# Scan decays in a PSUM bank, value products in one bank, and a buffer of its own for the output product

## What was changed

The decays go to PSUM bank 7, with one place instead of two, and ScalarE writes them one piece later, behind the saved state. All batches but the last put their value products into bank 6. The products begin at the fourth piece instead of the second (square) or third (triangular). In the first half of the scan GpSimd's product with the output factors goes to a buffer of its own, `hc`, so it no longer waits for the saved state; the wait stands ahead of the next input product instead. In the later half (`decay_places = 2`, `hc = hx`) the decays and the product stay where they were.

```diff
--- before.py
+++ after.py
@@ -405,7 +405,12 @@
 
 def shares(b):
 
-    return (4, 4, 4, 4, 4, 4, 8) if is_square(b) else (0, 4, 4, 4, 4, 8, 8)
+    return (0, 0, 8, 4, 4, 8, 8) if is_square(b) else (0, 0, 4, 4, 8, 8, 8)
+
+
+def value_bank(b):
+
+    return 7 if b == NB - 1 else 6
 
 
 def value_steps(U):
@@ -461,10 +466,10 @@
 
 def unit_decay(k, u):
     A, s = k.ac, k.sem
-    if u >= 2:
-        A.wait_ge(s("scanned"), u - 1)
+    if u >= k.decay_places:
+        A.wait_ge(s("scanned"), u + 1 - k.decay_places)
     for a in range(ET):
-        ins = A.activation(k.dc[:, u % 2, a, :], k.dl(u // NS)[:, a, :], ACT.Exp, scale=k.alog[:, a, u % NS:u % NS + 1])
+        ins = A.activation(k.dc[:, u % k.decay_places, a, :], k.dl(u // NS)[:, a, :], ACT.Exp, scale=k.alog[:, a, u % NS:u % NS + 1])
     ins.then_inc(s("decay"), 1)
 
 
@@ -485,7 +490,7 @@
         V.wait_ge(s("state"), u - NS + 1)
     for a in range(ET):
         h = k.hx[:, b, a, :]
-        ins = V.tensor_tensor_scan(h, k.dc[:, b, a, :], h, k.last[:, i, a:a + 1] if c else 0.0, ALU.mult, ALU.add)
+        ins = V.tensor_tensor_scan(h, k.dc[:, u % k.decay_places, a, :], h, k.last[:, i, a:a + 1] if c else 0.0, ALU.mult, ALU.add)
     ins.then_inc(s("scanned"), 1)
 
 
@@ -501,9 +506,9 @@
     y = k.ym(u // NS)
     G.wait_ge(s("scanned"), u + 1)
     G.wait_ge(s(f"row1{b}"), 16 * (u // 2 + 1))
-    G.tensor_tensor(k.hx[:, b, :, :], k.hx[:, b, :, :], bcast(k.bc[:, 1, b, :], 1, ET), ALU.mult).then_inc(s("h_c"), 1)
+    G.tensor_tensor(k.hc[:, b, :, :], k.hx[:, b, :, :], bcast(k.bc[:, 1, b, :], 1, ET), ALU.mult).then_inc(s("h_c"), 1)
     G.wait_ge(s("h_c"), u + 1)
-    G.tensor_tensor(y, y, k.hx[:, b, :, :], ALU.add).then_inc(s("y_sum"), 1)
+    G.tensor_tensor(y, y, k.hc[:, b, :, :], ALU.add).then_inc(s("y_sum"), 1)
 
 
 def fetch_tile(k, n):
@@ -660,8 +665,8 @@
         if steps[0] == 0:
             E.wait_ge(s("vb"), b + 1)
             E.wait_ge(s("prob_turned"), NTH * (b + 1))
-            if b >= 2:
-                E.wait_ge(s("oL"), b - 1)
+            if 0 < b < NB - 1:
+                E.wait_ge(s("oL"), b)
         for f in steps:
             c, i0 = f % 4, 0 if is_square(b) else f // 4
             if i0 == NTH - 1:
@@ -669,7 +674,7 @@
                 of = k.probT[x][:, o:o + WIN]
             else:
                 of = k.probT[x][:, 0:NTH * STRIDE[x]].rearrange("p (i n) -> p i n", i=NTH)[:, i0:NTH, WIN * f:WIN * (f + 1)]
-            mm = E.matmul(ps[WIN * c:WIN * (c + 1), 6 + x, WIN * i0:WIN * NTH], k.vb[:, x, NTH * c + f // 4, :], of, start=f < 4, stop=f >= HALF - 4,
+            mm = E.matmul(ps[WIN * c:WIN * (c + 1), value_bank(b), WIN * i0:WIN * NTH], k.vb[:, x, NTH * c + f // 4, :], of, start=f < 4, stop=f >= HALF - 4,
                           skip_group_check=True)
         if steps[-1] == HALF - 1:
             mm.then_inc(s("value_mm"), 1)
@@ -679,7 +684,7 @@
         E.wait_ge(s("ot"), b + 1)
         of = k.oT[:, b % 2, :].rearrange("p (i q v) -> p q i v", q=4, v=DV0)
         for q in range(4):
-            mm = E.matmul(ps[WIN * q:WIN * (q + 1), 6 + b % 2, 256:256 + DV0 * NTH], k.pick[:], of[:, q, :, :], start=True, stop=True, skip_group_check=True)
+            mm = E.matmul(ps[WIN * q:WIN * (q + 1), value_bank(b), 256:256 + DV0 * NTH], k.pick[:], of[:, q, :, :], start=True, stop=True, skip_group_check=True)
         mm.then_inc(s("pick_mm"), 1)
 
     queries(0, 0, ps[:, 5, :])
@@ -735,7 +740,7 @@
         V.wait_ge(s("value_mm"), b + 1)
         if b >= 2:
             V.wait_ge(s("pick_mm"), b - 1)
-        V.transpose(k.oT[:, b % 2, :], ps[:, 6 + b % 2, 0:WIN * NTH]).then_inc(s("ot"), 1)
+        V.transpose(k.oT[:, b % 2, :], ps[:, value_bank(b), 0:WIN * NTH]).then_inc(s("ot"), 1)
 
     def moments(i, src):
 
@@ -843,7 +848,7 @@
 
         to = k.oL1[:, b] if b < H0 else k.oL2[:, b - H0]
         A.wait_ge(s("pick_mm"), b + 1)
-        A.activation(to.rearrange("p i v -> p (i v)"), ps[:, 6 + b % 2, 256:256 + DV0 * NTH], ACT.Copy).then_inc(s("oL"), 1)
+        A.activation(to.rearrange("p i v -> p (i v)"), ps[:, value_bank(b), 256:256 + DV0 * NTH], ACT.Copy).then_inc(s("oL"), 1)
 
     def visit(what, i, z):
 
@@ -925,11 +930,13 @@
         j = step_of(U)
         if j is not None:
             branch(j)
+        elif U >= FIRST:
+            j = step_of(U - 1)
+            if scanned_in(j - 1) is not None:
+                unit_state(k, scanned_in(j - 1))
             if scanned_in(j) is not None:
                 A.wait_ge(s("half_pool"), at["pool"]["du"])
                 unit_decay(k, scanned_in(j))
-        elif U >= FIRST and scanned_in(step_of(U - 1) - 1) is not None:
-            unit_state(k, scanned_in(step_of(U - 1) - 1))
     weights(len(COMBINE) + 1, COMBINE_LAST, H0)
     gathered(NB - 2)
     gathered(NB - 1)
@@ -1051,7 +1058,6 @@
                 combine(n + 1, h0, h1, H0 + 2 * h1)
 
     def outputs(u):
-        G.wait_ge(s("state"), u + 1)
         unit_outputs(k, u)
         if u % NS == NS - 1:
             c = u // NS
@@ -1067,6 +1073,8 @@
         if j is not None:
             branch(j)
             if scanned_in(j) is not None:
+                if scanned_in(j) >= 2:
+                    G.wait_ge(s("state"), scanned_in(j) - 1)
                 unit_inputs(k, scanned_in(j))
             if scanned_in(j - 1) is not None:
                 outputs(scanned_in(j - 1))
@@ -1980,7 +1988,7 @@
             V.wait_ge(s("state"), u - NS + 1)
         for a in range(ET):
             h = k.hx[:, b, a, :]
-            ins = V.tensor_tensor_scan(h, k.dc[:, b, a, :], h, k.last[:, i, a:a + 1], ALU.mult, ALU.add)
+            ins = V.tensor_tensor_scan(h, k.dc[:, u % k.decay_places, a, :], h, k.last[:, i, a:a + 1], ALU.mult, ALU.add)
         ins.then_inc(s("scanned"), 1)
 
     heads_dve(k)
@@ -2241,7 +2249,8 @@
             k.mu, k.mz = (w[:].rearrange("p h d -> p (h d)")[:, 0:ET * TH].rearrange("p (a t) -> p a t", a=ET) for w in (k.wqT, k.wkT))
             k.mxp = wqk0[:].rearrange("p (a t) -> p a t", a=ET)
             k.hat, k.mxT = k.y0[:, 0, :].rearrange("p (t d) -> p t d", d=P), k.y0[:, 1, :]
-            k.dc, k.hx = (k.work[:, i, :].rearrange("p (b a t) -> p b a t", b=2, a=ET) for i in range(2))
+            k.decay_places, k.dc = 1, k.ps[:, 7, :].rearrange("p (b a t) -> p b a t", b=1, a=ET)
+            k.hx, k.hc = (k.work[:, i, :].rearrange("p (b a t) -> p b a t", b=2, a=ET) for i in range(2))
             k.dl, k.du, k.ym, k.zg = (piece_of(x) for x in (k.delta, k.mu, k.y0, k.mz))
             k.ev = {e: Events(names) for e, names in HALF_EVENTS.items()}
             opening_sp(k)
@@ -2290,7 +2299,9 @@
             k.nmxl, k.suml, k.recl = sb("nmxl", [P, 2, H], c=c), sb("suml", [P, H], c=c), sb("recl", [P, H], c=c)
             k.bnst, k.mv, k.rs = sb("bnst", [P, 4, 6], c=c), sb("mv", [P, 4, 2], c=c), sb("rs", [P, 4], c=c)
             k.dl, k.du, k.ym = (lambda c, x=x: x for x in (dl, du, ym))
+            k.decay_places = 2
             k.dc, k.hx = (k.acc[:, 8 * i:8 * i + 8, :].rearrange("p (b a t) d -> p b a (t d)", b=2, a=ET) for i in range(2))
+            k.hc = k.hx
             k.accf = k.wqk[0][:, 0:T].rearrange("p (t d) -> p t d", d=P)
             k.band32 = k.qT.rearrange("p (a j) n -> p a (j n)", a=2)
             transformer_sp(k)
```

## The program it belongs to

```python
# attention: x is (1, 2048, 128), 16 heads, value width 8
A = jnp.einsum('bhnd,bhmd->bhnm', q, k) / jnp.sqrt(128.0)
A = jax.nn.softmax(jnp.where(mask, A, -jnp.inf), axis=-1)
sa = jnp.einsum('bhnm,bhmd->bnhd', A, v)
...
# state-space block: 256 channels, 16 states
def step(h, inp):
    d_t, B_t, C_t, x_t = inp
    dA = jnp.exp(d_t[..., None] * A)
    dBx = d_t[..., None] * B_t[:, None, :] * x_t[..., None]
    h = h * dA + dBx
    y = jnp.sum(h * C_t[:, None, :], axis=-1)
    return (h, y)
```

## Baseline

| What | Before |
|---|---|
| time, median of 3 | 2651.05 us (2650.94 to 2651.4) |
| profiled execution, time / span | 2648.06 us / 2646.3 us |
| mean granted TensorE clock | 0.978 of full speed |
| TensorE matmul busy | 2376.9 us (90%) |
| VectorE busy | 2351.0 us (89%) |
| ScalarE busy | 1850.7 us (70%) |
| GpSimd busy | 1887.6 us (71%) |
| from 600 to 977 us: busy TensorE / VectorE / ScalarE / GpSimd | 292.1 / 373.4 / 213.0 / 298.9 us |

### Its profile

The page is one execution under the profiler, slowest core; times in us unless marked ns, Lnnn a source line. Parts: engine busy times, 40 slices in busy tenths (PEclk is TensorE's granted clock), DMA queues, the critical chain, the costliest instruction groups (busy, mean ns, idle before and its releaser), DMA issues. The chain is left out here.

```text
span 2646.3 us, 67497 instructions
## 1 busy us (share of the span) xinstructions
PE 2376.9 (90%) x26742; PEld 1412.5 (53%) x26742; DVE 2351.0 (89%) x2535; ACT 1850.7 (70%) x4093; POOL 1887.6 (71%) x1739
## 2 busy tenths in 40 slices
PE   7999999797877787989989999999999999999997
PEld 4444433333222234666656666666666666666665
DVE  6778879979999997899858899999998999899994
ACT  4666554555565554777768888888888888888884
POOL 2441242247877866777668899989998999899991
PEclk9999999999999998999989999999999999999999
DMA  3000000012222211120111112111211122111101
GB/s 106 9 10 10 9 7 9 23 19 46 49 50 52 49 33 35 52 57 14 46 49 32 36 30 64 40 30 38 64 44 26 36 66 41 25 35 37 31 22 39
DMA packets 171111, 97.22 MB, mean 37 GB/s; under 512 B 97155, under 2 KB 167791, under 8 KB 169263
## 3 DMA queue, kind: packets, MB, share of 16 engines
q1 hardware_dynamic: 170799, 92.91, 15.3%
HBM read 66.91 MB, written 7.08 MB: 28 GB/s over the span
## 5 line engine op out<-in xcount | busy, mean ns | idle before, releaser
L603 PE MATMUL ps<-xnT,qp 128*128 128x512 f32 (+3 forms) x1280 | 571.2, 565 | 28.8 <-ACT prob L828 28.1
L828 ACT ACTIVATE prob<-ps,mneg,shift 128x1024 f32<-128x1024 f32 (+7 forms) x384 | 366.0, 954 | 304.2 <-DVE mneg L723 302.2
L1901 DVE TENSOR_TENSOR area<-ps,tab 128x2048 f32<-128x2048 f32 x192 | 430.4, 2283 | 64.8 <-ACT area L1687 40.1
L723 DVE TENSOR_REDUCE mneg<-ps 128x1 f32<-128x1024 f32 (+7 forms) x384 | 339.4, 884 | 71.4 <-PE ps L603 70.9
L1418 PE MATMUL ps<-wqk,area 128*128 128x512 f32 x768 | 359.4, 610 | 28.4 <-DVE area L1967 23.7
L2088 POOL TENSOR_TENSOR area<-area,rn 128x1024 f32<-128x1024 f32 x192 | 370.5, 1950 | 7.5
L731 DVE STREAM_TRANSPOSE area<-prob 128x1024 f32<-128x1024 f32 (+7 forms) x384 | 350.8, 914 | 25.2 <-ACT prob L828 23.6
L1508 PEld LDWEIGHTS ps<-wvo,area 128*128 128x128 f32 x3072 | 352.1, 192 | 26.9 <-issue 20.9
L1508 PE MATMUL ps<-wvo,area 128*128 128x128 f32 x3072 | 358.8, 275 | 3.3 <-ACT area L1736 3.3
L603 PEld LDWEIGHTS ps<-xnT,qp 128*128 128x128 f32 x1280 | 221.4, 197 | 223.7 <-issue 170.2
L1729 ACT ACTIVATE ps<-ps,nmxl 128x64 f32<-128x64 f32 x1536 | 321.3, 343 | 5.7 <-DVE nmxl L1881 5.5
(11 more groups left out here) (273 smaller groups left out, 4366.3 us busy)
## 6 DMA issues: line engine op xcount, KB each, us to landing
xe<-bc_scratch SPq DMA_DIRECT2D x128, 128.0 KB, 3.7
area<-bc_scratch SPq DMA_DIRECT2D x128, 128.0 KB, 4.0
staged<-values_scratch SPq DMA_DIRECT2D x192, 32.0 KB, 1.9
wqk<-lwqk_dram SPq DMA_DIRECT2D x6, 1024.0 KB, 6.5
xp<-xc SPq DMA_DIRECT2D x96, 48.0 KB, 2.7
xc<-xs SPq DMA_DIRECT2D x96, 32.0 KB
wvT<-lwvT_dram SPq DMA_DIRECT2D x6, 512.0 KB, 7.8
wo<-lwo_dram SPq DMA_DIRECT2D x6, 512.0 KB, 10.0
```

What stands on the lines that cost most here:

```text
L603: mm = E.matmul(ps[:, r + o // 512, 0:w], k.qp[:, group % 2, i * P:(i + 1) * P], k.xnT[:, k0 + o:k0 + o + w], start=o // 512 != masked, st ...
L723: V.tensor_reduce(k.mneg[:, U:U + 1], of, X_AXIS, ALU.max, negate=True).then_inc(s("top"), 1)
L828: A.activation(k.prob[:, U % 2, 0:nk], ps[:, r:r + 2, :].rearrange("p a b -> p (a b)")[:, 0:nk], ACT.Exp, bias=k.mneg[:, U:U + 1], scale=k ...
L1901: V.tensor_tensor(k.rot[:, n % 2, w, :, :].rearrange("p c (h d) -> p c h d", d=DH), bcast(heads(what, n), 1, 2), bcast(k.tab[:, n % FRAME, ...
```

## Measured

The edit saved 2.3% of the run time.

The changed kernel takes 2589.22 us in the median (2583.2 to 2591.35, 4 runs); the kernel before took 2650.99 us (2644.24 to 2651.4, 4 runs, three of them those of the table of before). The ratio is 0.9769, with a 95% interval of 0.9746 to 0.9792, that is 55 to 67 us faster. The prediction was 2609 us with a range of 2596 to 2628: the direction is right, the gain is half as large again as forecast.

A forecast was written before the change was run, and what follows sets the result against it. The prediction took VectorE to bound the attention stage that carries 64 scan units. From 2651 us it took 56 us off for shorter scans and added 14 us for short waits, giving 2609 us, range 2596 to 2628.

The forecast's parts named there:

- VectorE bounds the stage: Attention stage with 64 scan units, 600 to 977 us: VectorE bounds it, busy 186.88 of 188 and 186.52 of 189 us.
- a scan with PSUM decays costs 0.70 us instead of 1.137 us, 56 us in all: 128 scans on VectorE beside attention: decays in PSUM take 128 x (1.137 - 0.70) us, about 56 us, off VectorE.
- a VectorE product with a PSUM operand: Rotary product, first operand in PSUM: stays within 2274 to 2293 ns over 192 instances, GpSimd mostly busy; scans expected likewise.
- the slow pair of scans: Attention stage timeline: two scans beside a GpSimd product took 2.67 us, against 1.37 us with GpSimd idle.
- 12 to 14 us of it are given back as short waits: Scan stage: GpSimd and TensorE come close to VectorE in triangular batches, so 12 to 14 us return as waits.
- GpSimd's wait for the state is worth nothing: Scan stage: GpSimd no longer waits for the saved state, but GpSimd does not bound the stage.
- the later writing of the decays by ScalarE costs nothing: Scan stage: ScalarE, busy 213 of 377 us, now writes decays behind the exponentials; no term in the sum.
- the later value products are worth zero, give or take 3 us: TensorE, almost full before 600 us: later value products move work without adding any; zero, give or take 3 us.
- The way to the slower side: PSUM scans still collide with GpSimd; one value bank makes TensorE wait 0.4 us in 47 batches: 2670 us; slower 0.04.

## Review

### Why the gain was larger than predicted

**The main cause.** In the kernel before, VectorE's scan read two SBUF tensors, and a scan that began while a GpSimd product was running stood still until the product was over: 85 of the 128 scans did so, and each ended 0.55 to 0.57 us after that product. VectorE bounds the stage in which the first 64 scan units run beside the attention, so that standing still was on the path that sets the end. With the decays in a PSUM bank VectorE's busy time for the 128 scans fell from 145.5 to 86.2 us and the stage, from the first scan's start to the last one's, from 375.3 to 317.9 us. With this one buffer put back into SBUF and all else as changed, the scans took 141.1 us, the stage 370.7 us and the kernel 2640.24 us instead of 2589.22 us; so the placement is 51 of the 62 us. With the decays in SBUF but GpSimd's products cut to a sixteenth, the scans took 96.3 us and the kernel 2598.9 us: it is the meeting with GpSimd that costs, not the reading of SBUF.

**That VectorE bounds the stage: right.** It was busy 373.4 of 377 us, and is busy 314.1 of 319.4 us now.

**That a scan with PSUM decays costs 0.70 us instead of 1.137 us, 56 us in all: right in kind, 3 us too small.** It costs 0.673 us of busy time, and the term is 59.3 us. The 1.137 us was busy time per scan, the 0.70 us the duration of a single one; two scans of a unit overlap by 0.08 us, so the two figures do not quite match. Some 4 us of the 59.3 came without PSUM: with the one place in SBUF the scans took 141.1 us, not 145.5. The forecast also leaned on a VectorE product with a PSUM operand whose 192 durations lie within 20 ns beside a busy GpSimd. That GpSimd was busy there its rows did not show; the trace does, 1385.4 of the 1643.6 us behind the start of the next stage. And the slow pair of scans that it read, 2.67 us, had met two GpSimd instructions and not one, the end of a value spread and then the product.

**That 12 to 14 us of it are given back as short waits: this step failed.** The stage gave up 57.4 of the 59.3 us that VectorE was relieved of, so 1.9 us were given back; VectorE's idle time in it rose from 3.6 to 5.3 us. I had taken engines that come close to VectorE in busy time for engines that would hold it up. GpSimd is now busy 281 of 319 us and TensorE 276, and neither does. Why they do not was not tried; the likely reason is that two places for the scan buffers and three pairs of score banks let them run ahead in the square batches. What was tried is whether GpSimd's new buffer prevented the give-back: with the output product in place again, and GpSimd again waiting for the saved state, the kernel took 2589.96 us, 0.7 us more, so it did not.

**How the 20 us between 2609 and 2589.2 us add up:** 12.1 us of give-back that did not come (14 less 1.9), 3.3 us more from the scans (59.3 less 56), 2.4 us before the first scan, which the forecast had put at nothing give or take 3, and 2 us left over. The stages behind the scans took 1637 to 1652 us from trace to trace with the same code, so the last 2 us are within that.

**That GpSimd's wait for the state is worth nothing: right,** within 2 us, by the same run. **That the later writing of the decays by ScalarE costs nothing: right;** with one place for the decays in SBUF and the late order, the value products and the output buffer as changed, the kernel took 2640.24 us; with the value products alone changed it took 2643.15 us.

**That the later value products are worth zero, give or take 3 us: at the edge.** With the value part alone changed the first scan started 2.8 us earlier and the next stage 3.5 us earlier; by the medians it was 7 us, with an interval of 2 to 12 us.

**The way to the slower side** (a PSUM operand does not keep a scan clear of GpSimd, and the one value bank makes TensorE wait for the copy out) did not come about: none of the 128 PSUM scans took over 751 ns, and the kernel with the value part alone changed was not slower.

### What to carry to other kernels

Look at the minimum and the maximum of a VectorE operation, not at its mean: where the minimum is far below the mean and the operation reads two SBUF tensors, lay the timeline of GpSimd beside it. If VectorE bounds that stretch and a PSUM bank is free, try one operand there; here that brought the scans down to about their number times the shortest duration. Before taking off part of such a gain for "the next engine is close", look at the idle time of the bounding engine: here it was 1% before, the next engine was busy 88% of the shorter stage, and nearly all of the gain arrived. A run that shortens GpSimd's instructions and leaves the operands where they are shows whether the meeting costs or the reading of SBUF.

### What the runs showed of the hardware

- A scan and a GpSimd product hold each other up, and VectorE loses more by it. In the kernel before, two scans that began at 909.27 us took 2.67 us, twice the time of two alone (1.37 us), and GpSimd's product that met them took 1.69 instead of about 1.28 us. The order was this: the first scan met the end of a value spread, which ended at 909.76 us, and took 1.03 us; the product waited for the rest of that scan; the second scan then waited for the whole product, and took 1.72 us. Over the stage VectorE's busy time fell by 59.3 us with the change and GpSimd's by 17.9 us (298.9 to 281.0).

```profile
907.86 1.90 POOL L948 TENSOR_TENSOR vb<-staged,own 128x1024 f32<-128x1024 f32 x1
```

```profile
L488 DVE TENSOR_TENSOR_SCAN area<-area,last x1: 1031/1031/1031, 909.3 to 909.3; 128x256 f32<-128x256 f32 x1
```

```profile
L488 DVE TENSOR_TENSOR_SCAN area<-area,last x1: 1721/1721/1721, 910.2 to 910.2; 128x256 f32<-128x256 f32 x1
```

- ScalarE writes a 128 x 256 exponential to PSUM a little faster than to SBUF: 460 ns against 497 ns in the median of 128.

```profile
L467 ACT ACTIVATE area<-area,alog x128: 492/497/505, 596.2 to 968.3; 128x256 f32<-128x256 f32 x128
```

```profile
L472 ACT ACTIVATE ps<-area,alog x128: 455/460/487, 596.0 to 911.0; 128x256 f32<-128x256 f32 x128
```

- The second half of the scan still has its decays in SBUF, and the changed kernel's line for it still shows the spread:

```profile
L1991 DVE TENSOR_TENSOR_SCAN acc<-acc,last x128: 717/989/2330, 1370.0 to 2493.4; 128x256 f32<-128x256 f32 x128
```
